# A hybrid block on eight cores: the rotary embedding of the first q and k tiles on VectorE, late loads behind the first scores, more warm-up products

## The diff under test

It has four parts. VectorE alone makes the rotary embedding of tiles 0 and 1, the partner rows in a buffer of their own (`turned`), so that it waits for the scaled copy but no longer for the sums of squares; GpSimd's share of tiles 2 and 3 waits until the low part of tile 1 is made. TensorE makes both halves of raw tile 0 before tile 1, issues the first spread between the norms of tiles 2 and 3, and VectorE takes the move of the second spread from ScalarE. The queue waits for the first unit of scores before it issues `rows` and all loads behind it. The warm-up has 14 products in place of 11, and 4 more stand between the transposes and the raw products.

```diff
...
             stats mv lnv rstd xn xt evac hi lo
-            sum_out raw sq qs ssq rot rln rr t1 t2 t3 odd_t2 odd_t3 t4 qk_hi qk_lo spread qk_a qk_v v vev
+            sum_out raw sq qs ssq cos turned sin sums01 rot rln rr t1 t2 t3 odd_t2 odd_t3 t4 qk_hi qk_lo spread qk_a qk_v v vev
             guard_s guard_m guard_n guard_t guard_c
...
         SPREADS = ((0, 0, 2), (1, 0, 4), (0, 2, 6), (1, 2, 6))
-        MOVED_BY_ACT = 2
+        MOVED_BY_ACT = 1
         LATE = [(i, b) for i in (2, 3) for b in range(HEAD_PAIRS)]
...
             load("w2", ldw2, t["w2t"].rearrange("(f p) n -> p f n", p=P))
+            sp.wait_ge(s["score"], 1)
             load("rows", rows[:, :, :].rearrange("p a n -> p (a n)"), t["rows"].partition_broadcast(P))
...
                     pool.wait_ge(s["qs"], i + 1)
+                    pool.wait_ge(s["qk_lo"], 2)
                     g.tensor_tensor(t1[:, i, :], qs[:, i, :], rope[:, 0, :], ALU.mult).then_inc(s["t1"], 1)
...
-                pool.wait_ge(s["rot"], i + 1)
+                pool.wait_ge(s["rot"], i - 1)
                 g.tensor_tensor(sq[:, i, :], sq[:, i, :], rope[:, 1, :], ALU.mult).then_inc(s["odd_t2"], 1)
-                pool.wait_ge(s["t1"], i + 1)
-                pool.wait_ge(s["odd_t2"], i // 2 + 1)
+                pool.wait_ge(s["t1"], i - 1)
+                pool.wait_ge(s["odd_t2"], 1)
                 g.tensor_tensor(t1[:, i, :], t1[:, i, :], sq[:, i, :], ALU.add).then_inc(s["odd_t3"], 1)
...
             pool.wait_ge(s["ld_rope"], LD)
-            rope_cosines(0, 1)
-            odd_sum(1)
             rope_cosines(2, 3)
...
-            pool.wait_ge(s["odd_t3"], QT)
+            pool.wait_ge(s["odd_t3"], 1)
             pool.wait_ge(s["rr"], 2 * QT)
...
             rms_ln(2)
-            rms_ln(3)
             for k in range(MOVED_BY_ACT):
...
                 a.activation(*spread_move(*SPREADS[k], 2), ACT.Copy).then_inc(s["qk_a"], 1)
+            rms_ln(3)
             rms_exp(2)
...
+            turned = prob[:, 0:2, :]
+
+            def cosines(i):
+                dve.wait_ge(s["qs"], i + 1)
+                v.tensor_tensor(t1[:, i, :], qs[:, i, :], rope[:, 0, :], ALU.mult).then_inc(s["cos"], 1)
+
+            def turn(i):
+                dve.wait_ge(s["qs"], i + 1)
+                v.stream_shuffle(turned[:, i, :], qs[:, i, :], ROPE_PARTNER).then_inc(s["turned"], 1)
+
+            def sines(i):
+                dve.wait_ge(s["turned"], i + 1)
+                v.tensor_tensor(turned[:, i, :], turned[:, i, :], rope[:, 1, :], ALU.mult).then_inc(s["sin"], 1)
+
+            def turned_sum(i):
+                dve.wait_ge(s["cos"], i + 1)
+                dve.wait_ge(s["sin"], i + 1)
+                v.tensor_tensor(t1[:, i, :], t1[:, i, :], turned[:, i, :], ALU.add).then_inc(s["sums01"], 1)
+
             def even_sines(i):
-                dve.wait_ge(s["rot"], i + 1)
+                dve.wait_ge(s["rot"], i - 1)
                 v.tensor_tensor(sq[:, i, :], sq[:, i, :], rope[:, 1, :], ALU.mult).then_inc(s["t2"], 1)
...
             def even_sum(i):
-                dve.wait_ge(s["t1"], i + 1)
-                dve.wait_ge(s["t2"], i // 2 + 1)
+                dve.wait_ge(s["t1"], i - 1)
+                dve.wait_ge(s["t2"], 1)
                 v.tensor_tensor(t1[:, i, :], t1[:, i, :], sq[:, i, :], ALU.add).then_inc(s["t3"], 1)
...
                 dve.wait_ge(s["rr"], i + 1)
-                dve.wait_ge(s[("t3", "odd_t3")[i % 2]], i // 2 + 1)
+                if i < 2:
+                    dve.wait_ge(s["sums01"], i + 1)
+                else:
+                    dve.wait_ge(s[("t3", "odd_t3")[i % 2]], 1)
                 v.tensor_tensor(t1[:, i, :], t1[:, i, :], rr[:, i, :], ALU.mult).then_inc(s["t4"], 1)
...
+            def high_part(i):
+                dve.wait_ge(s["t4"], i + 1)
+                v.tensor_copy(qk_hi[:, i, :], t1[:, i, :]).then_inc(s["qk_hi"], 1)
+
+            def low_part(i):
+                dve.wait_ge(s["qk_hi"], i + 1)
+                v.tensor_tensor(qk_lo[:, i, :], t1[:, i, :], qk_hi[:, i, :], ALU.subtract).then_inc(s["qk_lo"], 1)
+
             def in_parts(*tiles):
...
                 for i in tiles:
-                    dve.wait_ge(s["t4"], i + 1)
-                    v.tensor_copy(qk_hi[:, i, :], t1[:, i, :]).then_inc(s["qk_hi"], 1)
+                    high_part(i)
                 for i in tiles:
-                    dve.wait_ge(s["qk_hi"], i + 1)
-                    v.tensor_tensor(qk_lo[:, i, :], t1[:, i, :], qk_hi[:, i, :], ALU.subtract).then_inc(s["qk_lo"], 1)
+                    low_part(i)
...
             dve.wait_ge(s["ld_cst"], LD)
-            partners(0, 1)
-            even_sines(0)
-            even_sum(0)
+            turn(0)
+            cosines(0)
+            sines(0)
+            turn(1)
+            turned_sum(0)
+            cosines(1)
+            sines(1)
             normed(0)
-            in_parts(0)
+            turned_sum(1)
+            high_part(0)
             normed(1)
-            in_parts(1)
-            partners(2, 3)
+            low_part(0)
+            high_part(1)
+            low_part(1)
+            partners(2)
+            move_early(1)
+            partners(3)
             even_sines(2)
...
             pe.wait_ge(s["setup_p"], 1)
-            keep_warm(11)
+            keep_warm(14)
             pe.wait_ge(s["ld_cst"], LD)
             ln_transposes(0, 0)
+            keep_warm(4)
             pe.wait_ge(s["ld_wqk"], LD)
...
-            for h in range(HALVES):
-                pe.wait_ge(s["evac"], h + 1)
-                for i in range(2):
+            for i in range(2):
+                for h in range(HALVES):
+                    pe.wait_ge(s["evac"], h + 1)
                     rows_half(RAW_BANK[i], wqkv, raw_columns(i), h, "raw")
...
             raw(3)
-            norm(2)
-            norm(3)
             def v_rows(tt):
...
             pe.wait_ge(s["ld_parts"], LD)
+            norm(2)
+            spread(0)
+            norm(3)
             pe.wait_ge(s["qs"], 2 * QT)
-            for k in range(3):
-                spread(k)
+            spread(1)
+            spread(2)
...
                 if k == 0:
-                    pe.wait_ge(s["qk_v"], 1)
+                    pe.wait_ge(s["qk_v"], 2)
                     spread(3)
                 elif k <= HALVES:
-                    pe.wait_ge(s["qk_v"], k + 1)
+                    pe.wait_ge(s["qk_v"], k + 2)
                     for tt in half_tiles(k - 1):
...
                         pe.wait_ge(s["qk_a"], MOVED_BY_ACT)
+                        pe.wait_ge(s["qk_v"], 1)
                     if quads[1] == 1:
...
```

## The computation

```python
x = x + attn_a(layernorm(x))     # 16 heads of 16, the part that the change touches
x = x + ffn(layernorm(x))        # ternary weights, width 1024
x = x + attn_b(layernorm(x))     # selective scan, d_inner 512, 16 states
x = x + ffn(layernorm(x))

def attn_a(x):
    q, k, v = split(x @ w_qkv)                   # (n, heads, 16)
    q, k = rmsnorm(q, q_scale), rmsnorm(k, k_scale)
    q = q * cos + rot(q) * sin                   # rot: the halves of a head swapped, signed
    k = k * cos + rot(k) * sin
    p = softmax(q * 16 ** -0.5 @ k.T)
    return (p @ v) @ w_proj + b_proj
```

## Where the time went without the edit

| | before |
|---|---|
| median of 3 runs | 262.45 us (261.57 to 265.34) |
| the profiled execution, its own time | 264.63 us |
| its span, slowest core (4) | 262.8 us |
| spans of the cores 0 to 7 | 261.0, 256.1, 258.9, 259.4, 262.8, 253.9, 257.9, 259.0 us |
| mean granted clock of the cores 0 to 7 | 0.876, 0.895, 0.895, 0.897, 0.885, 0.892, 0.907, 0.895 |
| busy on core 4 | PE 207.6, DVE 189.5, ACT 158.9, POOL 140.3 us |

### Its profile

The page is one execution under the profiler, slowest core; times in us unless marked ns, Lnnn a source line. Parts: engine busy times, 40 slices in busy tenths (PEclk is TensorE's granted clock), DMA queues, the critical chain, the costliest instruction groups (busy, mean ns, idle before and its releaser), DMA issues. The chain is left out here.

```text
span 262.8 us, 3364 instructions; the slowest of 8 cores (253.9 to 262.8 us)
## 1 busy us (share of the span) xinstructions
PE 207.6 (79%) x1146; PEld 114.8 (44%) x1146; DVE 189.5 (72%) x261; ACT 158.9 (60%) x290; POOL 140.3 (53%) x120
## 2 busy tenths in 40 slices
PE   6795499999999999956996889636962968298582
PEld 6551143121286697842562456102720533164361
DVE  4139955869775572899948999789499985974422
ACT  3265466999647935885659746974156296710292
POOL 3058515800045003069997999999569987600100
PEclk9589959999999999995899599985899597779998
DMA  5999300000000001828400000000000000001001
GB/s 145 287 298 263 92 4 0 2 0 1 2 0 4 0 2 44 280 105 238 185 0 1 0 1 2 0 0 0 0 2 0 0 1 0 0 2 41 0 2 40
DMA packets 9575, 13.46 MB, mean 51 GB/s; under 512 B 2772, under 2 KB 7188, under 8 KB 9556
## 3 DMA queue, kind: packets, MB, share of 16 engines
q1 hardware_dynamic: 9556, 13.21, 16.6%
HBM read 12.62 MB, written 0.59 MB: 50 GB/s over the span
## 5 line engine op out<-in xcount | busy, mean ns | idle before, releaser
L451 POOL TENSOR_TENSOR arena<-qk,arena 128x1020 f32<-128x1020 f32 (+1 forms) x31 | 72.9, 2353 | 18.1 <-DVE arena L1015 11.7
L1041 DVE TENSOR_TENSOR_SCAN arena<-ps,arena 128x512 f32<-128x512 f32 x64 | 74.1, 1204 | 7.4 <-ACT ps L669 7.3
L669 ACT ACTIVATE ps<-h_lo,vec 128x255 f32<-128x255 f32 x128 | 54.5, 469 | 32.8 <-DVE arena L1041 32.7
L1503 PE MATMUL ps<-arena,cst 64*64 64x512 f32 x256 | 39.2, 703 | 13.0 <-DVE arena L1049 11.5
L612 ACT ACTIVATE arena<-ps 128x1536 f32<-128x1536 f32 (+1 forms) x22 | 30.4, 1414 | 7.7 <-PE ps L1343 7.1
L1474 PE MATMUL ps<-qk,cst 128*128 128x256 f32 x44 | 17.6, 539 | 18.6 <-DVE arena L1049 18.6
L1049 DVE TENSOR_TENSOR arena<-arena,ps 128x1024 f32<-128x1024 f32 (+1 forms) x23 | 26.4, 1150 | 1.6 <-PE ps L1503 1.5
L484 POOL TENSOR_TENSOR arena<-arena 128x1024 f32<-128x1024 f32 x10 | 23.5, 2354 | 5.7 <-DVE arena L1041 5.7
L1474 PEld LDWEIGHTS ps<-qk,cst 128*128 128x128 f32 x44 | 10.2, 254 | 29.8 <-DVE arena L1049 27.7
L1503 PEld LDWEIGHTS ps<-arena,cst 64*64 64x64 f32 x256 | 8.5, 150 | 27.9 <-DVE arena L1049 14.1
L425 POOL TENSOR_SCALAR qk<-cst,vec 128x128 f32<-128x128 f32 x8 | 4.8, 617 | 23.8 <-DVE arena L953 23.8
(11 more groups left out here) (166 smaller groups left out, 383.5 us busy)
## 6 DMA issues: line engine op xcount, KB each, us to landing
arena<-bc_rows SPq DMA_DIRECT2D x8, 512.0 KB, 6.6
arena<-bc_rows SPq DMA_DIRECT2D x10, 128.0 KB, 3.9
h_hi<-in_w1t SPq DMA_DIRECT2D x1, 1024.0 KB, 12.8
h_lo<-in_w2t SPq DMA_DIRECT2D x1, 1024.0 KB, 15.7
win<-in_w_in SPq DMA_DIRECT2D x1, 768.0 KB, 8.5
xa<-in_x SPq DMA_DIRECT2D x2, 256.0 KB, 3.0
wqkv<-in_w_qkv SPq DMA_DIRECT2D x1, 512.0 KB, 7.5
arena<-in_rope SPq DMA_DIRECT2D x1, 512.0 KB, 9.3
```

The lines of the kernel that those rows point to most:

```text
L451: g.tensor_tensor(states[i % DEEP][:, :, first:CT], du[:, c, :, first:CT], bbc[:, c, n, first:CT].unsqueeze(1).to_broadcast([P, DT, CT - f ...
L669: ins = a.activation(ps[:, DECAY_BANKS[k % len(DECAY_BANKS)], e * CT + 1:(e + 1) * CT], delta[:, c, d, 1:CT], ACT.Exp, scale=aneg[:, d, n: ...
L1041: v.tensor_tensor_scan(flat, ps[:, DECAY_BANKS[k % len(DECAY_BANKS)], :], flat, 0.0, ALU.mult, ALU.add).then_inc(s["scan"], 1)
L1503: ins = mm(out_[o * HR:(o + 1) * HR], weights[rows_, rows_], src[rows_], start=start, stop=stop, skip_group_check=True)
```

## A guess before measuring

The prediction took the slowest core's way to the first scores, with its early clock fall, as the bound: last low part 5.2 us earlier, plus a few tenths at the exponentials, about 5.6 us; 262.45 - 5.6 = 256.8 us, between 252.8 and 261.2.

## On the chip

The kernel now needs 1.2% less time.

| | before | after |
|---|---|---|
| median of 6 runs each | 263.57 us (261.57 to 265.34) | 259.95 us (259.6 to 260.7) |
| ratio after/before over the undisturbed runs of both, with its 95% interval | | 0.9875 [0.9828, 0.9921] |
| span of the profiled execution, slowest core (4 in both) | 262.8 us | 258.0 us |
| mean of the eight cores' spans | 258.6 us | 255.7 us |

The change makes the kernel 1.25% faster by this ratio; 256.8 us were forecast. In part of the executions the cores of one or both dies were granted a lower clock than the others, often near 0.81 for most of the program, so that only the other, undisturbed runs are compared in time, and mean spans over several runs are of the cores with a mean granted clock of at least 0.85.

The account below looks back on a forecast made before the run.

Parts of the forecast that it names:

- VectorE's chain: Rotary embedding of tiles 0 and 1: fourteen operations at 0.7 us without GpSimd beside, 9.5 us with some waiting for tile 1.
- the held loads: Loads the queue holds back until the first scores: claimed to be off the path, with no gain counted.
- the clock of the raw products: Raw products on core 4: if the clock is kept, their 4.24 us shrink by half, a gain of 2.1 us.
- extra warm-up products: Ahead of the transposes three more cut the gap from 2.0 to about 0.9 us; four behind fill most of the weights' wait.
- the 3.26 us of issue in front of the first scores: TensorE's issue time just before the first scores on core 4: claimed to stay at 3.26 us.
- The order of the raw products: Raw tile 0 made first on TensorE: VectorE starts half of that stage sooner, a gain of 2.0 us.
- the last of the sum: From low parts to the end: 5.2 us won should reach the end, giving about 5.6 us on the slowest core.
- a new wait: At the first exponentials: the one thing that could stop the gain; instead a few tenths more were expected from tiles 2 and 3.
- The prediction's own way to the other side: Clock falls anyway, four products cost 3.2 us where 0.8 was idle, tiles 2 and 3 delay third and fourth scores: 264 us.

## Looking back

### Why the prediction had the direction right and the size wrong

The forecast was 256.8 us, 5.65 us under the median of the three runs of before then known (262.45 us); measured were 3.62 us, from 263.57 us (six runs) to 259.95 us.

**The main cause of the gain** is that the v rows of the attention can start 4.3 us earlier (29.0 us in place of 33.3 us in the mean of the cores), and what follows in the attention with them: on the cores whose v rows ran at the full clock the fourth exponential stands 2.6 us and the first scan 75.8 us behind their start, in both kernels. It has two halves of like size at the fourth exponential. One is VectorE's chain on tiles 0 and 1, with the order of TensorE's work: alone they bring it 2.1 us forward. The other is the warm-up with the held loads: alone 2.0 us. Together they bring 4.2 us.

**Core 4 up to the last low part of tile 1.** The prediction added up 5.2 us: 2.1 us for the clock of the raw products, 2.0 us for their order, and 1.1 us for VectorE's chain. The core gained 7.2 us: 2.4 us in the raw products, 1.5 us from their end to the first shuffle, 2.45 us in the chain, and 0.8 us because the raw products started earlier (8.92 us in place of 9.76 us). The last term is chance: over the eight cores they start at 9.1 us before and 9.2 us after. In the mean the low part came 4.6 us earlier.

**VectorE's chain.** The prediction took fourteen operations at 0.7 us, 9.5 us with waits; they took 8.13 us, against 10.6 us in the kernel before for ten. The time fell in spite of more work because GpSimd does nothing beside it. With GpSimd released as soon as tile 2's copy was there, one cast took 1.50 us in place of 0.43 us, the chain 10.27 us, and the kernel 262.4 and 262.8 us: the whole gain was gone. The Trainium skill, page "GPSIMD Engine Reference", section "Specifications", has GpSimd's SBUF interfaces shared with VectorE, in contention with VectorE instructions in a 2-port perf mode or with two SBUF inputs. This case's trace agrees for the low part, which has two inputs and rose from 0.69 to 1.75 us. The fp32 cast, with one input, rose by as much, from 0.43 to 1.50 us; whether it ran in a 2-port perf mode no trace here shows.

**The clock of the slowest cores.** The prediction had extra warm-up products keep the clock through the raw products. They did: all eight cores took 3.6 to 3.7 us. With the old warm-up and all else changed, five cores took 4.7 to 6.1 us, at a granted 0.50 (1.2 GHz) after a gap of 1.8 us on core 1. But on the time the warm-up was worth little: without it the fourth exponential comes 0.8 us later in the mean of the cores, and their mean span is 0.5 us longer, no more than the scatter, where the prediction took 2.1 us for the slowest core.

**The branch.** The prediction let the 3.26 us of issue in front of the first scores stand, and called the held loads off the path. This step was wrong. The wait fell to 1.1 to 1.6 us, and came back as up to 4.6 us, with the first scores 2.4 us later in the mean, when the loads alone were issued freely. Between the spreads and the first scores lies a branch on a loaded value. With the loads held back the branch's record in the trace lasts 3.3 to 3.9 us, with the loads issued freely 4.0 to 6.9 us. On every core one 16 KB packet of instructions moves behind the branch's start, and the first scores follow its end by 1.5 to 2.0 us. The packet takes 0.9 to 1.4 us whether loads are in flight or not, but with them it starts 1.7 to 4.0 us behind the branch's start, in place of 0.9 to 1.5 us. VectorE's quicker chain alone makes this worse: with the old warm-up and the loads issued freely the branch takes 5.5 us in the mean, against 4.4 us in the kernel before, since TensorE reaches it earlier, while more loads are in flight. This is the larger part of why the two halves alone bring 1.3 and 2.5 us at the first scores, and together 5.3 us. The Trainium skill, page "Runtime: NRT & Kernel Launch", section "Instruction fetch mechanics", says that a taken branch whose target is outside the pages at hand forces a DMA fetch before execution goes on. The trace agrees: the packet stands between the start of the branch and the first scores on all cores. That TensorE waits for this packet is read from the steady distance of the scores behind it. What holds its start back while loads are in flight, the shared DMA engines or something ahead of them, the traces do not show.

**The order of the raw products.** Taken for 2.0 us, measured 0.9 us at the first shuffle with the order alone undone. The prediction had no term for the partner rows' own buffer, which no longer waits for the sums of squares; with the order undone and this buffer kept the shuffle still came 0.7 us sooner behind the raw products than in the kernel before.

**The step that failed is the last of the sum.** The prediction let the whole gain at the low parts reach the end on the slowest core, unless the first exponentials found a new wait, and it put that wait at nothing. That core's first scores came 8.8 us earlier, more than was forecast, and its end 4.8 us. Of the 4.0 us that are missing, 1.8 us went before the fourth exponential. TensorE has to make v rows and the remaining spreads between the first units of scores, and these wait for VectorE's move of the last early spread, behind tile 2's sum and product (1.57 us, GpSimd beside it). That chain came forward by less than the scores, and TensorE's granted clock fell to 0.50 at 26 us, after waits of 1.07 and 0.91 us, so that the first v rows took 3.78 us in place of the 1.99 us that they take at the full clock (2.73 us on this core before). In the mean of the cores 5.3 us at the first scores were 4.2 us at the fourth exponential. That the start of the v rows is the gate, and not their place among the scores, is shown by moving them one unit later: they started at the same 29.0 us, and the last exponential moved by 0.2 us. The prediction's own way to the other side had a part of this: tiles 2 and 3 did hold up the fourth exponential. But releasing GpSimd earlier, which it named as the reason, did not shorten the wait: it was 3.9 us in the mean in place of 2.2 us, with the v rows at the low clock on most cores. The other 2.2 us (1.2 us in the mean) went in and behind the scans, after 106 us, where the change touches nothing. The scans lasted 120.0 to 123.4 us on the cores of before and 121.7 to 123.4 us after, with TensorE's clock falling at different places on each core. Why the later part is longer in the mean is not settled.

**The slowest of eight.** The prediction reckoned with core 4, which was late from the start. After the change all cores start their scores within 1.1 us (5.8 us before), but their spans still lie between 249.3 and 258.9 us in the six runs, and each run's slowest core ends at 257.8 us or later with a mean of about 255.8 us. Evening out the start removed one reason for a slow core; another was there below it. With the loads, the warm-up or both undone the quickest runs took 259.7 to 260.0 us, as the changed kernel's.

### What to carry to other kernels

Time won ahead of a branch or a pipeline's start reaches the end only up to the next thing that has to be made there: find the instruction that every later unit stands behind (here the v rows, released by one VectorE move) and forecast its start, not that of the first unit. A branch has a price that depends on the loads in flight when the engine gets there (here 3.3 to 3.9 us without, up to 6.9 us with them), so work that brings a branch forward can make it dearer. Before two engines share a chain of fp32 elementwise work, compare the durations of the same line with and without the other engine at work; one engine alone can be faster. In a kernel timed by its slowest core, a cost that sits on a few cores is worth only the distance to the next core's own bad luck.

### What the runs showed of the hardware that was not expected

- A granted clock near 0.81 lasted from 34 to 36 us until 118 to 127 us in the traces, with TensorE busy all the time from 60 to 100 us. By the cores' mean clocks it came on four to eight cores in all eleven runs of the kernel with the warm-up and the loads alone, and on four to six in all four runs with the v rows one unit later. The kernel before, run beside them, had cores at a low clock in 8 of 16 runs, the changed kernel with the order of the raw products undone in 1 of 5. The changed kernel itself had none in six runs, but it was not run beside these. Core 0 in the first trace of the kernel with the warm-up and the loads alone, then in the second trace, where it was spared:

```profile
60.00:100.00 40.00, 40.00 (x252) 25.53 (x249) 23.06 (x47) 22.83 (x37) 7.11 (x9) 0.81 0.00 1
```

```profile
60.00:100.00 40.00, 39.50 (x276) 28.42 (x269) 24.16 (x51) 24.59 (x45) 9.48 (x10) 1.00 0.05 13
```

  Whether and how the order of the work brings it on was not tried.
- The held loads, issued 17 us later, ran beside the first exponentials, which kept their 1.45 us. Against the kernel with the loads issued freely the first scores came 2.4 us earlier, and 2.1 us of this is the shorter branch.
